# A mixture-of-experts feed-forward computed on expert-ordered tiles of the chosen token and expert pairs, with rows scattered through DRAM, on one Trainium2 core

**Profiler page.** How to read it: one execution, slowest core, us unless ns; L and a number is a source line. 1 busy time by engine, 2 the same in 40 slices (tenths; PEclk the granted TensorE clock), 3 DMA queues, 4 the chain that set the end, 5 groups by cost and what they waited for, 6 DMA issues and landing times. The chain is left out here.

```text
span 3168.4 us, 55368 instructions
## 1 busy us (share of the span) xinstructions
PE 2609.2 (82%) x17332; PEld 2250.7 (71%) x17336; DVE 2372.7 (75%) x5500; ACT 1453.3 (46%) x3375; POOL 1215.0 (38%) x1459
## 2 busy tenths in 40 slices
PE   3898756999884888888896799988799487999845
PEld 2787545999773777777775699977455367999742
DVE  4586266888874999999996488876577467888767
ACT  3221134777532222222222577753277255777424
POOL 0432024222252677767763133234565133222420
PEclk8798577999995899999998899999799688999977
DMA  3500000000001100000000011100000000000000
GB/s 86 177 1 5 0 17 7 17 15 13 19 2 42 38 21 21 21 14 7 1 1 16 26 34 33 33 24 15 1 2 1 17 1 14 16 14 11 16 28 27
DMA packets 54149, 67.53 MB, mean 21 GB/s; under 512 B 10283, under 2 KB 39283, under 8 KB 53974
## 3 DMA queue, kind: packets, MB, share of 16 engines
q1 hardware_dynamic: 53974, 65.35, 6.7%
HBM read 63.16 MB, written 12.66 MB: 24 GB/s over the span
## 5 line engine op out<-in xcount | busy, mean ns | idle before, releaser
L1315 PEld LDWEIGHTS bank<-ca_v_all,ca_c_prob_t 128*128 128x128 f32 x2560 | 347.8, 192 | 12.4 <-DVE ca_c_prob_t L1440 1.1
L1372 ACT ACTIVATE ca_c_prob<-ca_c_logit_neg,ca_c_max_h 128x128 f32<-128x128 f32 (+3 forms) x512 | 288.3, 563 | 139.5 <-DVE ca_c_max_h L1421 133.8
L1315 PE MATMUL bank<-ca_v_all,ca_c_prob_t 128*128 128x64 f32 x2560 | 350.2, 267 | 0.4 <-DVE ca_c_prob_t L1440 0.3
L1421 DVE CUSTOM_DVE_ANT_0 ca_c_logit_neg<-bank,ca_c_bias,ca_c_null_h 128x128 f32<-128x128 f32 (+3 forms) x512 | 278.9, 545 | 37.7 <-PE bank L1304 37.0
L1440 DVE COPY ca_c_prob_t<-bank 128x128 f32<-128x128 f32 (+3 forms) x512 | 250.6, 490 | 66.6 <-PE bank L1328 48.5
L1993 ACT ACTIVATE mf_sig<-mf_glu 128x512 f32<-128x512 f32 x128 | 80.9, 632 | 453.2 <-DVE mf_glu L2076 453.0
L2039 POOL TENSOR_TENSOR mf_gated<-mf_glu,mf_sig 128x512 f32<-128x512 f32 x128 | 189.2, 1478 | 183.7 <-ACT mf_sig L1993 183.7
L1328 PE MATMUL bank<-ident,ca_c_prob 128*128 128x128 f32 x1280 | 231.6, 279 | 2.7 <-ACT ca_c_prob L1372 2.7
L1928 PE MATMUL bank<-mf_tt_high,mf_w_high 128*128 128x512 f32 x512 | 209.7, 410 | 21.9 <-POOL mf_w_low L2020 19.7
L2087 DVE TENSOR_TENSOR mf_hid<-mf_gated,mf_lin 128x512 f32<-128x512 f32 x128 | 224.7, 1756 | 0.0
L1943 PE MATMUL bank<-mf_w_high,mf_hid_high 128*128 128x256 f32 x512 | 155.9, 304 | 82.6 <-POOL mf_hid_low L2031 40.2
(11 more groups left out here) (492 smaller groups left out, 7990.9 us busy)
## 6 DMA issues: line engine op xcount, KB each, us to landing
bias_copies<-bias_tables SPq DMA_DIRECT2D x2, 5120.0 KB, 31.6
ca_c_bias<-bias_copies SPq DMA_DIRECT2D x32, 256.0 KB, 2.7
Y<-c_mlp_w SPq DMA_DIRECT2D x16, 512.0 KB, 4.3
mf_raw<-L_ffn_mlp_w SPq DMA_DIRECT2D x8, 512.0 KB, 5.7
ba_c_bias<-fside_16xSxS SPq DMA_DIRECT2D x16, 256.0 KB, 2.7
ba_c_bias<-fside_16xSxS SPq DMA_DIRECT2D x16, 192.0 KB, 2.5
X<-x SPq DMA_DIRECT2D x1, 2048.0 KB, 8.9
mc_xt<-c_x_transposed SPq DMA_DIRECT2D x4, 512.0 KB, 5.1
```

Of the source, the lines that this page charges most:

```text
L1315: ins = nc.tensor.matmul(bank[4 + blk % 2][:, DH * r:DH * r + DH], prob_t[:, u % 2, P * c:P * c + P], v, start=c == 0, stop=c == r)
L1372: nc.scalar.activation(prob[:, u % 4, 0:wd], logit_neg[:, u % 4, 0:wd], ACT.Exp, bias=max_h[j][:, n:n + 1], scale=-1.0, accum_out=sum_h[j] ...
L1421: nc.vector.tensor_tensor_reduce(out=logit_neg[:, u % 4, 0:wd], in0=score_bank[u % 3][:, 0:wd], in1=bias_of(j, r), scale=-(dh ** -0.5) if ...
```

**Starting point.**

| | before |
|---|---|
| time, median of 3 | 3166.99 us (3164.34 to 3173.32) |
| profiled execution: time / span | 3170.06 / 3168.4 us |
| mean granted TensorE clock, share of full speed | 0.886 |
| busy share TensorE matmul / VectorE / ScalarE / GpSimd | 82% / 75% / 46% / 38% |
| HBM read / written | 63.16 / 12.66 MB |

**Reference program.**

```python
# t: 2048 tokens x 256, E = 8 experts, I = 512 inner values, K = 2 experts per token
t = x * rsqrt(mean(x * x) + 1e-5) * norm_scale
top_v, top_i = top_k(t @ gate_w + gate_b, 2)
probs = softmax(top_v)                      # weight we[token, expert], 0 where not chosen
for each expert e:
    h = t @ mlp1_w[e] + mlp1_b[e]           # 256 -> 1024
    glu, lin = min(h[::2], 7), clip(h[1::2], -7, 7)
    h = glu * sigmoid(1.702 * glu) * (lin + 1)
    acc += we[:, e] * (h @ mlp2_w[e] + mlp2_b[e])   # 512 -> 256
x = x + acc
```

**Patch.**

`moe_ffn` is rewritten. Routing also counts the pairs of each expert (two matmuls with constant matrices, then running sums on VectorE) and gives each of the 4,096 pairs (token, chosen expert) a slot in an expert-ordered array `sorted_rows` in DRAM, where an expert's run is padded to whole tiles of 128: 39 tiles hold any outcome. GpSimd scatters each token's normalized row, with its destination number and its weight, to its two slots by 32 indirect DMAs. A second block goes over the 39 tiles: load 128 rows (8 buffers), turn them, multiply in plain float32 with the weights of the tile's expert, read from SBUF at an address from a register, add the biases by a small matmul, clip, sigmoid, product, turn, second multiplication, scale by the weight, and an indirect DMA to the pair's place in `out_rows`. Each of these waits until the one before it has landed. In the end the rows of `out_rows` are loaded (2 for each token) and added to `X`. All experts' weights (12.6 MB) are loaded to SBUF once. At the start of the kernel `sorted_rows` (5.2 MB) is filled with empty rows.

```diff
+SLOTS = P * (2 * NT + E1 - 1)
+ROW = D + 2
...
+                for e in range(E):
+                    for k in range(KD):
+                        sp.dma_start(w1[:, e, k].rearrange("p s n -> p (s n)"), w1_d[e, P * k:P * k + P].rearrange("p s n -> p (s n)")).then_inc(w_in, 16)
+                    sp.dma_start(w2[:, e], w2_d[e].rearrange("(j p) n -> p j n", p=P)).then_inc(w_in, 16)
...
+                gp.wait_ge(slot_ready, 1)
+                gp.wait_ge(tn_copied, B)
+                for t in range(NT):
+                    for s in range(2):
+                        nc.gpsimd.indirect_dma_start(sorted_rows, bass.IndirectOffsetOnAxis(slot_int[:, s, t:t + 1].bitcast(U32), 0),
+                                                     row[:, t, s, :], None).then_inc(spread, 16)
...
+        NX, NY = 8, 4
...
         @block.sync
         def _(sp):
+            sp.wait_ge(spread, 16 * 2 * NT)
+            for i in range(NE):
+                if i >= NX:
+                    sp.wait_ge(y_out[(i - NX) % NY], 16 * ((i - NX) // NY + 1))
+                sp.dma_start(x_row[i % NX][:], sorted_rows[P * i:P * i + P]).then_inc(x_in[i % NX], 16)
+            for j in range(NY):
+                sp.wait_ge(y_out[j], 16 * len(range(j, NE, NY)))
+            for b in range(B):
+                sp.dma_start(res[:, TB * b:TB * b + TB].rearrange("p i s d -> p i (s d)"),
+                             out_rows[2 * S * b:2 * S * b + 2 * S].rearrange("(i p s) d -> p i (s d)", p=P, s=2)).then_inc(res_in[b], 16)
...
+            def scatter(i):
+                if i:
+                    gp.wait_ge(y_out[(i - 1) % NY], 16 * ((i - 1) // NY + 1))
+                gp.wait_ge(y_ready, i + 1)
+                nc.gpsimd.indirect_dma_start(out_rows, bass.IndirectOffsetOnAxis(x_row[i % NX][:, D:D + 1].bitcast(U32), 0),
+                                             y_row[i % NY][:], None).then_inc(y_out[i % NY], 16)
...
+            def up(i):
+                expert[i] = pe.value_load(tile_int[0:1, i:i + 1], min_val=0, max_val=E - 1)
+                pe.wait_ge(xt_ready, i + 1)
+                pe.wait_ge(pick_ready, i + 1)
+                for half, done, read in ((0, glu_done, glu_ready), (1, lin_done, lin_ready)):
+                    if i >= 2:
+                        pe.wait_ge(read, i - 1)
+                    dst = bank[2 * half + i % 2][:]
+                    for k in range(KD):
+                        nc.tensor.matmul(dst, xt[i % 2][:, k, :], w1[:, bass.ds(expert[i], 1), k, half, :], start=k == 0, stop=False)
+                    nc.tensor.matmul(dst, pick[i % 4][:], bias_row[:, I1 * half:I1 * half + I1], start=False, stop=True).then_inc(done, 1)
...
+            def down(i):
+                pe.wait_ge(ht_ready, i + 1)
+                if i:
+                    pe.wait_ge(y_ready, i)
+                dst = bank[7][:, 0:D]
+                for j in range(J):
+                    nc.tensor.matmul(dst, ht[i % 2][:, j, :], w2[:, bass.ds(expert[i], 1), j, :], start=j == 0, stop=False)
+                nc.tensor.matmul(dst, pick[i % 4][:], bias_row[:, 2 * I1:], start=False, stop=True).then_inc(downed, 1)
+
+            pe.wait_ge(w_in, 16 * 3 * E)
+            turn_x(0)
+            turn_x(1)
+            for i in range(NE + 2):
+                if i < NE:
+                    up(i)
+                if i >= 2:
+                    down(i - 2)
+                if i + 2 < NE:
+                    turn_x(i + 2)
+                if 1 <= i <= NE:
+                    turn_hid(i - 1)
...
+                sp.dma_start(sorted_rows.rearrange("(i p) d -> p i d", p=P),
+                             empty_row.unsqueeze(1).broadcast_to([P, SLOTS // P, ROW])).then_inc(rows_emptied, 16)
```

More of the change, by code:

```diff
@@ L1704, in sb @@
             return ctx.enter_context(nc.sbuf_tensor("mf_" + name, shape, dt))
-        lane = sb("lane", [P, E])
         g_norm = sb("g_norm", [P, KD])
[L1708 to L1718, removed]
+        w1 = sb("w1", [P, E, KD, 2, I1])
+        w2 = sb("w2", [P, E, J, D])
+        bias_row = sb("bias_row", [2 * E, NB], F32R)
+        tile_at = sb("tile_at", [P, NE])
+        tile_int = sb("tile_int", [P, NE], I32)
+        chosen = sb("chosen", [2 * E, NE])
+        params_in, w_in = sem("mf_params_in"), sem("mf_w_in")
+        spread = sem("mf_spread")
         with ExitStack() as inner:
@@ L1722, in tmp @@
                 return inner.enter_context(nc.sbuf_tensor("mf_" + name, shape, dt))
+            lane = tmp("lane", [P, E])
+            before = tmp("before", [P, P])
+            ones = tmp("ones", [P, P])
+            tile_index = tmp("tile_index", [P, NE])
+            row_lane = tmp("row_lane", [2 * E, 4])
+            gw = tmp("gw", [P, KD, E])
+            gb = tmp("gb", [P, E])
+            bias_raw = tmp("bias_raw", [2 * E, NB])
+            bias_bits = tmp("bias_bits", [2 * E, NB], I32)
+            bias_odd = tmp("bias_odd", [2 * E, NB])
             square = tmp("square", [P, 2, D])
@@ L1727, in moe_ffn @@
             rms = tmp("rms", [P, NT])
-            tn = tmp("tn", [P, 2, TB, D])
+            row = tmp("row", [P, NT, 2, ROW])
+            tt = tmp("tt", [P, KD, 2, S])
             logits = tmp("logits", [P, NT, E])
-            exp_in = tmp("exp_in", [P, NT, E])
-            ex = tmp("ex", [P, NT, E])
-            zsum = tmp("zsum", [P, NT])
             best = tmp("best", [P, NT, 8])
@@ L1735, in moe_ffn @@
             picked = tmp("picked", [P, NT, 2])
-            wt = tmp("wt", [E, NT, P])
-            tt = tmp("tt", [P, KD, NT * P])
-            tt_bits = tmp("tt_bits", [P, KD, NT * P], I32)
-            stepped = sem("mf_stepped")
[L1741 to L1746, removed]
+            gap = tmp("gap", [P, NT])
+            gex = tmp("gex", [P, NT])
+            share = tmp("share", [P, NT, 2])
+            hot = tmp("hot", [P, 2, NT, E])
+            mask = tmp("mask", [P, NT, E])
+            run = [tmp(f"run{j}", [P, NT, E]) for j in range(2)]
+            count = tmp("count", [P, E])
+            count_int = tmp("count_int", [P, E], I32)
+            tiles_int = tmp("tiles_int", [P, E], I32)
+            tiles = tmp("tiles", [P, E])
+            ends = [tmp(f"ends{j}", [P, E]) for j in range(2)]
+            slot = tmp("slot", [P, NT, E])
+            slot_hot = tmp("slot_hot", [P, 2, NT, E])
+            slot_at = tmp("slot_at", [P, 2, NT])
+            slot_int = tmp("slot_int", [P, 2, NT], I32)
+            past = tmp("past", [P, NE, E])
+            stepped = sem("mf_stepped")
+            ms_ready, sd_ready, rms_ready = sem("mf_ms_ready"), sem("mf_sd_ready"), sem("mf_rms_ready")
+            tn_ready, tn_copied, tn_turned, tt_ready = sem("mf_tn_ready"), sem("mf_tn_copied"), sem("mf_tn_turned"), sem("mf_tt_ready")
+            logits_done, gap_ready, gap_done = sem("mf_logits_done"), sem("mf_gap_ready"), sem("mf_gap_done")
+            ones_ready, numbered = sem("mf_ones_ready"), sem("mf_numbered")
+            mask_ready, counted, share_set = sem("mf_mask_ready"), sem("mf_counted"), sem("mf_share_set")
+            slot_ready, x_added = sem("mf_slot_ready"), sem("mf_x_added")
             block = inner.enter_context(nc.Block())
@@ new lines, in _ @@
+                st.after(ins)
+                nc.vector.tensor_tensor(gap[:], best[:, :, 1], best[:, :, 0], ALU.subtract).then_inc(gap_ready, 1)
+                for t in range(NT):
+                    ins = nc.vector.max_index(best_at[:, t, :], best[:, t, :], logits[:, t, :])
+                st.after(ins)
+                st.after(nc.vector.tensor_copy(picked[:], best_at[:, :, 0:2]))
+                lanes = lane[:].unsqueeze(1).broadcast_to([P, NT, E])
+                for s in range(2):
+                    ins = nc.vector.tensor_tensor(hot[:, s], lanes, picked[:, :, s:s + 1].broadcast_to([P, NT, E]), ALU.is_equal)
@@ new lines, in _ @@
+                st.after(ins)
+                nc.vector.tensor_tensor(mask[:], hot[:, 0], hot[:, 1], ALU.add).then_inc(mask_ready, 1)
+                dv.wait_ge(gap_done, 1)
+                st.after(nc.vector.tensor_scalar(share[:, :, 0], gex[:], 1.0, None, ALU.add))
+                st.after(nc.vector.reciprocal(row[:, :, 0, D + 1], share[:, :, 0]))
+                nc.vector.tensor_tensor(row[:, :, 1, D + 1], gex[:], row[:, :, 0, D + 1], ALU.mult).then_inc(share_set, 1)
+                dv.wait_ge(counted, 1)
@@ new lines, in _ @@
+                total = bank[7][:, P:2 * P].rearrange("p (t e) -> p t e", e=E)
+                st.after(nc.vector.tensor_copy(run[0][:], total))
+                for n in range(4):
+                    d = 1 << n
+                    nc.vector.tensor_copy(run[1 - n % 2][:, 0:d], run[n % 2][:, 0:d])
+                    st.after(nc.vector.tensor_tensor(run[1 - n % 2][:, d:], run[n % 2][:, d:], run[n % 2][:, :NT - d], ALU.add))
+                st.after(nc.vector.tensor_scalar(count_int[:], run[0][:, NT - 1, :], float(P - 1), None, ALU.add))
@@ new lines, in _ @@
```

(241 more changed lines are left out.)

251 lines of the change are left out of this document (54 added, 197 removed).

**Estimate beforehand.** TensorE was to bound the new tiles. Routing, spreads, tiles and reading back sum to 457 us, plus 10 us at the start, against 743 us removed: gain 276 us, time 2,890 us, range 2,800 to 3,000.

**Effect.** The edit saved 9.9% of the run time.

| | before | after |
|---|---|---|
| time, median | 3165.66 us (4 runs) | 2853.77 us (2852.39 to 2855.20, 4 runs) |
| ratio after / before | | 0.901, 95% interval 0.8995 to 0.9026 |
| profiled execution: time / span | 3170.06 / 3168.4 us | 2852.78 / 2851.0 us |
| mean granted TensorE clock | 0.886 | 0.881 |
| busy TensorE matmul / VectorE / ScalarE / GpSimd | 82% / 75% / 46% / 38% | 81% / 65% / 48% / 29% |

What follows compares the result with a forecast made beforehand.

Steps and rivals of the forecast that it cites:

- the spreads: New feed-forward, between routing and tiles: 32 indirect DMAs in a row that scatter the tokens' rows, forecast at 64 us.
- That the old loop was bound by the splitting on VectorE: Old expert loop, 679 us: bound by the splitting and threefold products over all experts, VectorE busy 94%, TensorE 85%.
- That TensorE bounds the tile, 7.5 us: New tile loop: TensorE needs 6.8 us a tile, VectorE 3 us; 7.5 us taken, 293 us for 39 tiles.
- The biases: New tile loop: adding the experts' biases was put at about 0.6 us of TensorE's 6.8 us a tile.
- register loads and waits: New tile loop: allowance that takes a tile from TensorE's 6.8 us to 7.5 us.
- The big matmuls and transposes: New tile on TensorE: 8 x 0.45 us up, 8 x 0.23 us down, 6 x 0.13 us for transposes.
- That 32 indirect DMAs cost 2 us each: New feed-forward, before the tiles: an assumed 2 us for each of 32 DMAs in a row, 64 us.
- Routing 60 us, reading back 25 us: Feed-forward's ends: routing without bias matmuls plus thirty short VectorE steps, 60 us; loading 4 MB of results with sums, 25 us.
- The weights behind it: New feed-forward: loading 12.6 MB of expert weights behind the routing takes about 55 us.
- Filling the empty rows delays the first loads, 10 us: Start of the kernel: filling the empty rows delays the first loads by about 10 us.
- the pipeline's ends: New tile loop: filling and draining the pipeline, forecast at 15 us besides the 293 us for 39 tiles.
- The strongest way to a slower kernel: Tile loop: scatters wait for each other, TensorE's clock drops, 15 us a tile; time about 3,280 us; slower given 0.04.

**Why the prediction was right, and which terms were off.**

**The main cause.** The feed-forward computes 39 tiles of 128 chosen pairs where it computed the equal of 128 such tiles, and so its expert loop fell from 679 to 302 us. With the other half of the change alone, plain float32 without any split but every expert over all tokens, the kernel took 3159.4 us against 3167.0 before (ratio 0.9967): 128 slices, each as much work as a tile, at TensorE's 5.16 us, 664 us in all. So dropping the split, though it took 248 us of work from VectorE, was worth 8 us; the rest of the 312 us comes from the choice, net of what the choice costs. That share is a difference: the choice with the split kept was not run. The books of the new feed-forward, in us: 39 tiles at 5.16 are 201; the biases by matmul 66 (39 x 1.70) and the transposes 26 (39 x 0.66) make 293, with the filling and draining of the pipeline 302; the spreads cost 44, the reading back 21, the routing is 49 where it was 64, and the start loses 17 to 19.

**Each step of the prediction.** *That the old loop was bound by the splitting on VectorE* explained only how it ran, not what it was worth: without the splitting TensorE set almost the same time, because a plain float32 matmul is two records of two full column times each, and cost more than the three `float32r` matmuls that it replaced (5.16 us of plain matmuls a slice; twelve `float32r` records of 512 columns at 0.23 us and twelve of 256 at 0.12 us are 4.2 us). The `float32r` rates are read from start to start in the old loop, where the granted clock was 1.00:

```profile
1667.11 0.39 PE L1928 MATMUL bank<-mf_tt_high,mf_w_low 128*128 128x512 f32 x1
1667.34 0.39 PE L1928 MATMUL bank<-mf_tt_low,mf_w_high 128*128 128x512 f32 x1
...
1689.52 0.28 PE L1943 MATMUL bank<-mf_w_low,mf_hid_high 128*128 128x256 f32 x1
1689.64 0.28 PE L1943 MATMUL bank<-mf_w_high,mf_hid_high 128*128 128x256 f32 x1
```

The Trainium skill says how dear float32 is in "FP8 and Floating Point Precision", section "TensorE Precision Notes": true FP32 makes four passes through the array. This trace agrees: 512 columns took 2 x 0.43 us in float32 and 0.23 us in `float32r`, 3.7 times as much. In the new loop, which TensorE bounds, plain float32 may therefore have cost time: with the split TensorE would have about 1 us less work a tile, an estimate from these rows, and no run tried it.

*That TensorE bounds the tile, 7.5 us:* right, 7.52 us, and shown twice: with TensorE's work cut by leaving out the bias matmuls the tile fell to 5.82 us, with the chain of scatters doubled it stayed at 7.52 us. That the number met 7.52 so closely is luck, since the parts were off in opposite ways. The biases were put at 0.6 us and cost 1.70: 1.15 us from their own starts to the next ones, and most of the rest in the big matmuls, which took longer beside them. For register loads and waits 0.7 us were put aside, and the trace shows no TensorE gap for them (a register load took 0.30 us in the sequencer, hidden). The big matmuls and transposes came to 5.82 us, where 6.2 were taken.

*That 32 indirect DMAs cost 2 us each:* this was the assumed price. They are issued one behind the other, 0.96 us of GpSimd and 0.30 us between, so 1.26 us and 44 us in all, not 64. Only a DMA that is awaited costs its whole way: with each tile's rows scattered twice, the second scatter behind the first, it was 2.68 us from the first issue to the second. The Trainium skill's "DMA: Bandwidth & Descriptors", section "Anatomy of one DMA — SWDGE (gpsimd) path", fits about 2.0 us plus bytes / 436e3 for one DMA; 131,072 bytes would make an estimated 2.3 us by it, and the trace shows a little more.

*Routing 60 us, reading back 25 us:* 49 and 21. The matmuls that added the second bias by the weights took 14 us in the routing before, and are gone from there. The counting took only 8 us, from 1004 to 1012 us. *The weights behind it, 55 us that were not in the sum:* they were issued from 968 us on and landed by about 1003 us, before the first spread at 1012 us, and cost nothing.

*Filling the empty rows delays the first loads, 10 us:* it cost 17 to 19 us. The term left out the wait ahead of the fill: the next loads were issued 7.8 us later, behind a late `iota`, and the first of them then took 10.4 us longer to be issued, behind the fill. With the `iota` and the fill moved behind those loads the kernel took 2833.9 us, 20 us less.

The sum was 467 us with the start and came to 432: the spreads (20), the routing (11), the pipeline's ends (6) and the reading back (4) were taken too dear, the start (7) too cheap. With the 5 us by which the old feed-forward was longer than the 743 us that were taken for it, this is most of the 36 us between the forecast gain and the measured one.

**The strongest way to a slower kernel** did not come: no scatter waited for the one before, and the granted clock in the tile loop was 0.99.

**What to carry to other kernels.**

When a change drops both work and a trick that made the work cheap, price them apart: here the trick's removal alone moved 8 us of 312, because the next engine stood at almost the same time. Then price the new loop by the one engine that has no gaps, small matmuls included, and treat a chain of waits as free as long as its whole length is below that engine's period. The period can be shorter at the loop's end: there a chain of 5.35 us stood against 3.65 us and not 7.52 us, and it cost 6 us. In this kernel a new transfer at the start was 20 us cheaper behind the loads that the first stage waits for.

**What the runs showed of the hardware.**

- A `float32r` matmul of 16 rows among float32 ones cost more than its columns: three of them (512, 512 and 256 columns) took 1.70 us of the tile, where `float32r` records in the loop before went at 0.23 us for 512 columns. Part of it is in the matmuls that follow (1.92 us against 1.72 us for four records of 512 columns). Whether the change of format or something else does this was not tried.
- GpSimd's first `iota` began 8.8 us after the instruction before it, and 10.4 us after it where it was moved to the next stage. What it waited for the trace doesn't show.
- A small load issued behind a transfer of 5 MB in the same queue took 10.7 us to be issued; in the kernel before it took 0.35 us. Queue order and shared DMA engines were not tried apart.
